# Eight-core CIN kernel: w0 on a second queue, b1 as host-laid rows, contiguous loads, chunk order, y2 in halves on 32-column tiles, tree folds

### What is the reference?

```python
B, D, F0 = 512, 16, 39
# x (B, 39, 16); w0 (39*39, 128); w1, w2 (39*128, 128); biases (128,)
x0 = xk = x
for w, b, fk in ((w0, b0, 39), (w1, b1, 128), (w2, b2, 128)):
    w = w.reshape(39, fk, 128)
    out = einsum('bid,bjd,ijs->bsd', x0, xk, w) + b[None, :, None]
    outs.append(out); xk = out
res = concatenate(outs[1:], axis=1)     # layers 1 and 2
return sum(res, axis=-1)                # (512, 256)
```

### What does the change do?

It does the following:

- The first two w0 parts are issued by ScalarE at its start; the last part by SyncE. The sums of w0 halves are made in five pieces. The buffer for z holds seven chunks, and layer 0 of group 0 takes all chunks for both tiles in turn.
- b1 is laid out by the host as 128 equal rows and loaded once to `b1t`, earlier in the queue; it enters as the addend of a lane of each tile's first VectorE quad. Before, two loads broadcast b1 from DRAM into the `slots` buffers. The first quad of a tile has three fields now, the others four.
- The loads of w0, x, x blocks, w1 and w2 read one contiguous run of DRAM each.
- The order of the quads is 0 to 9 in every tile, with a new split between ScalarE (S) and VectorE (V). The last two tiles are folded by three additions instead of one reduction; the last tile goes through h1 alone.
- y2 is made for 32 batch rows at a time, over four 32-column tiles of TensorE; the first half stands before the last g matmul. ScalarE copies two of the four partial sums, VectorE adds them in two levels, and each half is stored by itself.

```diff
 W0PARTS = [(0, 2), (2, 4), (4, NCH)]
+W0_BY_SCALAR = 2
+W0SUMS = [(0, 2, 0), (2, 4, 1), (4, 5, 2), (5, 6, 2), (6, NCH, 2)]
...
-WIDE = [min(QI, F - QI * k) for k in range(NQ)]
-
...
+SHORT = F - QI * (NQ - 1)
+WIDE = [SHORT] + [QI] * (NQ - 1)
+FIELD = [sum(WIDE[:k]) for k in range(NQ)]
+
+SPLIT = [
+    "SVSSVSVSVS",
+    "SVVSSVSSVS",
+    "SVSSSVVSSV",
+    "SVSSSVSVVS",
+    "SSVVSVSSSV",
+    "SVSSSSVSVV",
+    "SVSSSVVSVS",
+    "SVSVSSVSVV",
 ]
...
-NSUM = [len(s) - (1 if t < NT - 1 else 2) for t, s in enumerate(SQ)]
-BIAS = QI
-ACC = BIAS + 1
+VQ = [[k for k in range(NQ) if s[k] == "V"] for s in SPLIT]
+SQ = [[k for k in range(NQ) if s[k] == "S"] for s in SPLIT]
+
+NSUM = [len(s) - 1 for s in SQ]
+ACC = 0
 SUM = ACC + QI
 SLOTS = SUM + QI
+TREE = [NT - 2, NT - 1]
+HB = BC // 2
+HT = NT // 2
-ZRING = 4
-
-STEPS = [(t, k) for k in range(NQ) for t in range(TG)] + [(t, k) for t in range(TG, NT) for k in ORDER[t]]
+ZRING = NCH
+
+STEPS = [(t, k) for k in range(NQ) for t in range(TG)] + [(t, k) for t in range(TG, NT) for k in range(NQ)]
...
-INTO_G_STEP = [25, 32, 39, 50, 62, 69, 78]
+INTO_G_STEP = [25, 32, 39, 50, 62, 69, 76]
...
-L0_BOTH = 4
-
-LOADS = [('w1', 1), ('xc', 0), ('w1', 2), ('x', 0), ('w1', 3), ('x', 1), ('w1', 4), ('x', 2)]
+L0_BOTH = NCH
+
+LOADS = [('w1', 1), ('xc', 0), ('b1', 0), ('w1', 2), ('x', 0), ('w1', 3), ('x', 1), ('w1', 4), ('x', 2)]
...
-        w0ab = w0ab.rearrange("p (h c s) -> p h c s", h=2, c=NCH)
+        w0cols = [slice(2 * S * lo, 2 * S * hi) for lo, hi in W0PARTS]
...
-        bankl = bankv[len(V_AT) % RING]
+        banky = [bankh, bankv[len(V_AT) % RING]]
 
...
+        def run(dram, cols):
+
+            return dram[P * cols.start:P * cols.stop].rearrange("(p n) -> p n", p=P)
+
+        def x_run(g, lo, hi):
+
+            return run(xz, slice((g * XCH + lo) * GN, (g * XCH + hi) * GN)).rearrange("p (c n) -> p c n", n=GN)
+
+        def blocks_run(n):
+
+            width = TG * GC * BT
+            return run(xblocks, slice(n * width, (n + 1) * width)).rearrange("p (t n) -> p t n", t=TG)
 
...
-            c = slice(*W0PARTS[n])
-            wait(s_w0in[n], 16)
-            return engine.tensor_tensor(w0s[:, c, :], w0ab[:, 0, c, :], w0ab[:, 1, c, :], ALU.add)
+            lo, hi, part = W0SUMS[n]
+            c = slice(lo - W0PARTS[part][0], hi - W0PARTS[part][0])
+            halves = w0ab[:, w0cols[part]].rearrange("p (h c s) -> p h c s", h=2, s=S)
+            wait(s_w0in[part], 16)
+            return engine.tensor_tensor(w0s[:, lo:hi, :], halves[:, 0, c, :], halves[:, 1, c, :], ALU.add)
...
             sp.dma_start(fsel, xsel).then_inc(s_fsel, 16)
-            sp.dma_start(x[0][:, XA, :], xz[:, 0, XA, :]).then_inc(s_xa, 16)
-            for n, (lo, hi) in enumerate(W0PARTS):
-                sp.dma_start(w0ab[:, :, lo:hi, :], w0pq[:, :, lo:hi, :]).then_inc(s_w0in[n], 16)
-            sp.dma_start(x[0][0:LR, XC, :], xz[0:LR, 0, XC, :]).then_inc(s_xa, 16)
+            sp.dma_start(x[0][:, XA, :], x_run(0, XA, XA + 1)[:, 0, :]).then_inc(s_xa, 16)
+            for n in range(W0_BY_SCALAR, len(W0PARTS)):
+                sp.dma_start(w0ab[:, w0cols[n]], run(w0pq, w0cols[n])).then_inc(s_w0in[n], 16)
+            sp.dma_start(x[0][0:LR, XC, :], x_run(0, XC, XC + 1)[0:LR, 0, :]).then_inc(s_xlast, 16)
             sp.dma_start(b0c[:, :], b0rows).then_inc(s_first, 16)
             for n in range(2):
-                sp.dma_start(wf[:, columns(n)], w1[:, columns(n)]).then_inc((s_wfirst, s_win[0])[n], 16)
+                sp.dma_start(wf[:, columns(n)], run(w1, columns(n))).then_inc((s_wfirst, s_win[0])[n], 16)
             for what, n in LOADS:
                 if what == "w1":
                     load_w1(n)
                 elif what == "x":
                     load_x(1, n)
+                elif what == "b1":
+                    sp.dma_start(b1t[:, :], b1rows).then_inc(s_b1, 16)
                 else:
                     sp.dma_start(xc[:, :, :], xn).then_inc(s_xc, 16)
 
-            for s in s_sel:
-                sp.wait_ge(s, 1)
-            sp.wait_ge(s_xl, 1)
-            for p in range(2):
-                sp.dma_start(slots[p][:, BIAS, :], b1.partition_broadcast(P)).then_inc(s_const, 16)
-            sp.dma_start(b2r[:, :], b2.partition_broadcast(1)).then_inc(s_const, 16)
-
-            sp.dma_start(xblk[:, 0:TG, :], xblocks[:, 0:TG, :]).then_inc(s_xk[0], 16)
+            sp.dma_start(b2r[:, :], b2.partition_broadcast(1)).then_inc(s_b2, 16)
+
+            sp.dma_start(xblk[:, 0:TG, :], blocks_run(0)).then_inc(s_xk[0], 16)
             for n in range(len(XPARTS)):
                 load_x(2, n)
             for n in range(1, NG):
                 tiles = slice(n * TG, (n + 1) * TG)
...
-            sp.wait_ge(s_ya, 1)
-            sp.dma_start(y2, y2s[:, :]).then_inc(s_out, 16)
-
-            sp.wait_ge(s_out, 32)
+            for n in range(2):
+                sp.wait_ge(s_ya, n + 1)
+                sp.dma_start(y2[n * HB:(n + 1) * HB, :], y2s[n][:, :]).then_inc(s_out, 16)
+
+            sp.wait_ge(s_out, 48)
 
         @block.scalar
         def _(act):
+            for n in range(W0_BY_SCALAR):
+                act.dma_start(w0ab[:, w0cols[n]], run(w0pq, w0cols[n])).then_inc(s_w0in[n], 16)
...
             round_w1(0)
-            round_w1(1)
 
             act.wait_ge(s_first, 16)
             round_h0(0, 0)
             round_h0(0, 1)
+            round_w1(1)
             round_w1(2)
             round_w1(3)
...
-            act.wait_ge(s_y, 1)
-            nc.scalar.activation(y2l[:, :], bankh[BC:2 * BC, 0:S], ACT.Copy).then_inc(s_yl, 1)
+            for n in range(2):
+                act.wait_ge(s_y, n + 1)
+                for q in range(2):
+                    nc.scalar.activation(y2l[n][:, q, :], banky[n][q * HB:(q + 1) * HB, 0:S], ACT.Copy).then_inc(s_yl, 1)
 
         @block.vector
         def _(dve):
...
             def fold(t):
 
-                lanes = slots[t % 2][:, BIAS if t < NT - 1 else ACC:SLOTS, :]
-
-                dve.wait_ge(s_const, 16 * 3)
+                lanes = slots[t % 2]
+
                 dve.wait_ge(s_q, Q_AT[t, NSUM[t]] + 1)
                 dve.wait_ge(s_v, V_DONE[t, VQ[t][-1]])
+                if t in TREE:
+                    n = 2 * TREE.index(t)
+                    nc.vector.tensor_tensor(lanes[:, ACC:SUM, :], lanes[:, ACC:SUM, :], lanes[:, SUM:SLOTS, :],
+                                            ALU.add).then_inc(s_fp, 1)
+                    dve.wait_ge(s_fp, n + 1)
+                    nc.vector.tensor_tensor(lanes[:, 0:2, :], lanes[:, 0:2, :], lanes[:, 2:4, :], ALU.add).then_inc(s_fp, 1)
+                    dve.wait_ge(s_fp, n + 2)
                 if t:
 
                     dve.wait_ge(s_g, t)
-                nc.vector.tensor_reduce(h1[:, :], lanes.rearrange("p c s -> p s c"), AX.X, ALU.add).then_inc(s_f, 1)
+                if t in TREE:
+                    nc.vector.tensor_tensor(h1[:, :], lanes[:, 0, :], lanes[:, 1, :], ALU.add).then_inc(s_f, 1)
+                else:
+                    nc.vector.tensor_reduce(h1[:, :], lanes.rearrange("p c s -> p s c"), AX.X, ALU.add).then_inc(s_f, 1)
+
+            def add_half(n):
+
+                for q in range(2):
+                    dve.wait_ge(s_yl, 2 * n + q + 1)
+                    nc.vector.tensor_tensor(y2m[n][:, q, :], banky[n][(q + 2) * HB:(q + 3) * HB, 0:S], y2l[n][:, q, :],
+                                            ALU.add).then_inc(s_ym, 1)
+                dve.wait_ge(s_ym, 2 * n + 2)
+                nc.vector.tensor_tensor(y2s[n][:, :], y2m[n][:, 0, :], y2m[n][:, 1, :], ALU.add).then_inc(s_ya, 1)
...
+                        seed = prod[:, P_AT[t, 0] % PRODS, m * S:(m + 1) * S] if m < SHORT else b1t[:, :]
                         if n:
 
                             dve.wait_ge(s_v, V_DONE[t, VQ[t][n - 1]] - QI + m + 1)
                         nc.vector.scalar_tensor_tensor(
                             out=part, in0=bankv[v % RING][:, m * S:(m + 1) * S], scalar=xc[:, t, i:i + 1],
-                            in1=part if n else prod[:, P_AT[t, 0] % PRODS, m * S:(m + 1) * S],
+                            in1=part if n else seed,
...
-
-                t = NT - 1
-                o, moving = bankl[:, 0:BT * GC], xblk[:, t, :]
-
-                pe.wait_ge(s_v, QI * (len(V_AT) - RING + 1))
-                pe.wait_ge(s_const, 16 * 3)
-                nc.tensor.matmul(o, slots[t % 2][:, BIAS, :], moving, start=True, stop=False)
-
-                pe.wait_ge(s_s, S_AT[t, SQ[t][-1]] + 1)
-                for n in range(BIAS - WIDE[SQ[t][-1]], BIAS):
-                    nc.tensor.matmul(o, slots[t % 2][:, n, :], moving, start=False, stop=False)
-
-                pe.wait_ge(s_f, t + 1)
-                nc.tensor.matmul(o, h1[:, :], moving, start=False, stop=True).then_inc(s_g, 1)
-
+            def y2_half(n):
+
+                nc.tensor.matmul(banky[n][0:HB, 0:S], times_d[:, 0:HB], b2r[:, :], start=True, stop=False)
+                for i in range(F):
```

(128 more changed lines are left out.)

19 lines of the change are left out of this document (9 added, 10 removed), and 8 rows, old and new, of the table ORDER.

### What did one profiled run look like?

How to read it: one execution, slowest core, us unless ns; L and a number is a source line. 1 busy time by engine, 2 the same in 40 slices (tenths; PEclk the granted TensorE clock), 3 DMA queues, 4 the chain that set the end, 5 groups by cost and what they waited for, 6 DMA issues and landing times.

```text
span 100.1 us, 1576 instructions; the slowest of 8 cores (96.7 to 100.1 us)
## 1 busy us (share of the span) xinstructions
PE 89.2 (89%) x436; PEld 69.2 (69%) x436; DVE 70.1 (70%) x173; ACT 62.8 (63%) x214; POOL 56.1 (56%) x57
## 2 busy tenths in 40 slices
PE   6968799999789980899999999999999999997980
PEld 2557677768458840678888888788887888872970
DVE  0237479999999106997986809989889957986000
ACT  5400678998298980117588975978979989940010
POOL 6004545876404999707964998990882981860000
PEclk9999999999999998558999999999999999999999
DMA  2799999964489999994000000000000000000000
GB/s 57 120 227 290 301 316 331 339 87 16 49 302 303 358 352 325 322 322 185 0 0 3 7 0 0 0 0 0 3 3 0 0 7 0 0 0 0 13 0 13
DMA packets 5340, 11.64 MB, mean 116 GB/s; under 512 B 827, under 2 KB 2212, under 8 KB 5332
## 3 DMA queue, kind: packets, MB, share of 16 engines
q1 hardware_dynamic: 5332, 11.55, 39.6%
HBM read 11.48 MB, written 0.07 MB: 115 GB/s over the span
## 4 chain that ended last, share of the span: by engine, by line
PE 42%; issue 15%; POOL 12%; DMA 9%; ACT 8%; SPq 5%; DVE 5%; POOLq 1%; DVEq 0%
DMA wf<-in_w 9%; ACT prod L487 6%; PE banks L645 5%; PE banks L644 5%; POOL slots L635 5%; PE banks L648 5%; POOL slots L630 5%; PE bankh L669 5%; PE bankh L770 5%; DVE h L532 4%; PE bankv L644 4%; PE bankv L645 4%; PE bankv L648 4%; PE bankg L684 4%; SPq L372 2%
## 5 line engine op out<-in xcount | busy, mean ns | idle before, releaser
L487 ACT ACTIVATE prod<-banks,xc 128x128 f32<-128x128 f32 x181 | 50.1, 393 | 8.5 <-PE banks L648 8.1
L635 POOL TENSOR_TENSOR slots<-slots,prod 128x512 f32<-128x512 f32 (+1 forms) x23 | 27.8, 1211 | 3.2 <-ACT prod L487 1.3
L579 DVE SCALAR_TENSOR_TENSOR slots<-bankv,xc,slots 128x128 f32<-128x128 f32 x95 | 25.8, 341 | 0.3 <-PE bankv L648 0.2
L532 DVE TENSOR_REDUCE h<-slots 128x128 f32<-128x1152 f32 (+1 forms) x8 | 17.3, 2164 | 10.8 <-issue 5.5
L644 PE MATMUL banks<-wh,h0h 128*128 128x512 f32 (+1 forms) x48 | 22.2, 462 | 0.8 <-DVE wl L318 0.8
L645 PE MATMUL banks<-wl,h0h 128*128 128x512 f32 (+1 forms) x48 | 18.9, 394 | 0.0
L648 PE MATMUL banks<-wh,h0l 128*128 128x512 f32 (+1 forms) x48 | 18.7, 390 | 0.0
L669 PE MATMUL bankh<-z,w0s 128*128 128x256 f32 (+2 forms) x50 | 14.4, 374 | 2.3 <-POOL w0s L324 1.1
L630 POOL TENSOR_TENSOR slots<-prod 128x512 f32<-128x512 f32 x8 | 10.5, 1311 | 9.7 <-ACT prod L487 9.6
L644 PE MATMUL bankv<-wh,h0h 128*128 128x512 f32 (+1 forms) x32 | 14.8, 464 | 0.3 <-DVE wl L318 0.3
L350 POOL TENSOR_TENSOR z<-x 128x256 f32<-128x256 f32 x13 | 9.4, 732 | 9.0 <-DMA x<-in_xz 5.4
(11 more groups left out here) (60 smaller groups left out, 85.0 us busy)
## 6 DMA issues: line engine op xcount, KB each, us to landing
w2s<-in_w SPq DMA_DIRECT2D x4, 512.0 KB, 14.0
wf<-in_w SPq DMA_DIRECT2D x3, 512.0 KB, 8.7
x<-in_xz SPq DMA_DIRECT2D x3, 512.0 KB, 12.0
xblk<-in_xblocks SPq DMA_DIRECT2D x4, 320.0 KB, 19.9
x<-in_xz SPq DMA_DIRECT2D x3, 384.0 KB, 12.6
x<-in_xz SPq DMA_DIRECT2D x3, 256.0 KB, 12.4
prod<-in_w0pq SPq DMA_DIRECT2D x2, 256.0 KB, 5.0
wf<-in_w SPq DMA_DIRECT2D x2, 256.0 KB, 5.7
```

The lines of the kernel that those rows point to most:

```text
L487: a = nc.scalar.activation(to[:, lane], banks[S_AT[t, k] % RING][:, lane], ACT.Copy, scale=xc[:, t, i:i + 1])
L532: nc.vector.tensor_reduce(h1[:, :], lanes.rearrange("p c s -> p s c"), AX.X, ALU.add).then_inc(s_f, 1)
L579: nc.vector.scalar_tensor_tensor(out=part, in0=bankv[v % RING][:, m * S:(m + 1) * S], scalar=xc[:, t, i:i + 1], in1=part if n else prod[:, ...
L635: nc.gpsimd.tensor_tensor(sums[:, lanes], sums[:, lanes], second[:, lanes], ALU.add).then_inc(s_q, 1)
```

### How long did it take before?

| | before |
|---|---|
| time, median of 3 runs | 103.0 us (101.95 to 103.21) |
| the profiled execution's own time | 101.87 us |
| its span on the slowest core (core 2) | 100.1 us |
| spans of the cores | 96.7 us (core 5, clock 1.000) to 100.1 us (core 2, clock 0.966) |
| busy: TensorE, VectorE, ScalarE, GpSimd | 89%, 70%, 63%, 56% of the span |
| read from HBM | 11.48 MB |
| packets of the SyncE queue | 5332, 11.55 MB |

### What did the forecast say?

TensorE, busy 89% of the span, was taken to bound the kernel; its start, one hole and the tail could change. 103.0 - 4.5 (hole) - 0.7 (start) - 1.8 (tail) = 96.0 us, 8 times in 10 within 93.2 to 99.2.

### Faster or slower?

Faster: a run takes 6.9% less time than it did.

| | before | changed |
|---|---|---|
| time, median of 6 runs each | 102.69 us (101.95 to 103.51) | 95.2 us (94.95 to 95.94) |
| ratio | | 0.931, interval 0.924 to 0.938 |
| span of the slowest core | 100.1 us | 93.5 us |

A forecast was written before the change was run, and what follows sets the result against it.

The forecast's parts named there:

- the hole that the b1 loads made in the middle: After 20 us two b1 broadcasts hold the load queue some 7 us; host-laid rows remove the slump, counted 4.5 us.
- the start: Before the first quad: w0 issued earlier and summed in smaller parts, where VectorE waited 2.4 us; counted 0.7 us.
- the tail: After the last quad: half the y2 passes move under the last fold, the rest overlap over four tiles; counted 1.8 us.
- this chain: Group 2's operands come late: GpSimd waits 5.4 us, VectorE's fold is late, TensorE waits 3.2 us, its clock falls to 0.69.
- The forecast's two parts: Of the b1 gain on slow-clock cores: 3.2 us of TensorE waiting and about 2.4 us of slow clock.
- the wait ahead of the first g matmul: TensorE waits 3.2 us for VectorE's late fold; with b1 as host-laid rows this should go.
- the low clock: TensorE's granted clock of 0.69 over 36 to 44 us: 31% of 8 us, about 2.4 us, should go.
- each load of 64 KB: The two b1 broadcasts in the load queue, 64 KB each, together hold it for some 7 us.
- The late y2 half: At the end: as many passes as before, 2.3 us instead of 4.6 if the four 32-column tiles overlap.
- The final copies and additions: At the end, behind the last y2 pass: the longer final additions cost 0.4 us.
- the forecast's bound for no overlap: y2 passes in the tail: at 58 ns each, a half takes 4.6 us if the four tiles don't overlap.
- its slow case: No tile overlap, last g matmul delayed 1.5 us, half clock early, group 2's operands late: 105.5 us; chance of slower 0.01.

### Why was the prediction right, and where its terms were off?

The forecast was 96.0 us (93.2 to 99.2), as the sum of 4.5 us from the hole that the b1 loads made in the middle, 0.7 from the start and 1.8 from the tail. Measured were 95.2 us: 7.5 less than before instead of 7.0.

**The main cause: two broadcasts of b1 held the load queue.** With nothing changed but b1 as 128 host-laid rows, in the same two loads at the same place, the kernel fell from 102.75 to 97.58 us, ratio 0.9545. In the kernel before, the 256 packets of 512 bytes of the two broadcasts took 6 to 8.4 us from 20 us on, and the core's bandwidth fell from 339 to 87, 16 and 49 GB/s in three slices; as rows they took 1.4 to 2.8, and the slump was gone. The operands of group 2 stood behind them, so GpSimd, VectorE's fold and TensorE waited in turn, and TensorE's granted clock was 0.69 to 0.87 in 36 to 44 us on most cores. The forecast named this chain and sized it at 4.5 us; the run alone gave 5.2. On the mean of the cores, the first g matmul came 2.4 us earlier (40.5 to 38.1) and the stretch from there to the last quad became 1.4 us shorter (46.5 to 45.1), 3.8 us in all; the median time fell by more, as it goes by the slowest core. The forecast's two parts can be checked on core 2, on which they were counted. It gave 3.2 us to the wait ahead of the first g matmul; that wait did not go wholly, 0.7 us is left, and the first g matmul came 2.5 us earlier. It gave 2.4 us to the low clock; the stretch from there to the last quad became 2.5 us shorter (47.6 to 45.1). Core 5, which had the full clock before, had 45.0 us for that stretch already, as the forecast held. One reading was loose: the DMA engines' busy share was 0.6 in the first of the three slices and 0.4 in the other two only.

**A single broadcast did no such harm.** The forecast held each load of 64 KB to be slow. One broadcast at the early place in the changed kernel went through in 1.4 to 2.5 us and cost some 0.2 to 1.2 us. The two broadcasts of the kernel before, moved to that early place, held seven of eight cores for 3.5 to 5.7 us and made the kernel slower (104.64 against 102.55 us). So it was not the place. Two things are left, and no run separates them: that there are two in a row, and that they write into another buffer than the single one (rows of the host wrote into that same buffer in 1.4 to 2.8 us, so the buffer alone is not enough). Nor are the packets as such slow: with contiguous loads and the two broadcasts kept, one core's 256 packets took at most 27 ns each and were still spread over 6.5 us. What holds them, and why one core escaped when they stood earlier, stays open.

**The start was mis-sized, and its cause named wrongly in part.** The forecast counted 0.7 us for the start, from w0 issued earlier and summed in smaller parts. With w0 put back on SyncE's queue the changed kernel took 95.47 us, ratio 0.9315 against 0.9311: the second queue gives nothing that shows. The Trainium skill says so for loads in general (*DMA: Bandwidth & Descriptors*, "Issuing engines are not separate DMA queues"): issuing from several engines only saves the time on the sequencer. The trace agrees, with the first quad at 11.4 us either way. The start did move, by 1.3 us on the mean of the cores (12.8 to 11.45). Of this the five pieces and the chunk order account for some 0.7: with three pieces, four chunks and w0 on SyncE's queue put back, the first quad starts 0.73 us later (means of cores 4 to 7). The rest is not taken apart; kernels with the old start differ among themselves by 0.4 us (12.4 to 12.8). But little of it arrives. Against the kernel with b1 rows alone the first quad is 0.9 us earlier and the last quad ends 0.25 us earlier, and the start 0.73 us later cost 0.35 us at the end, which is within the spread of the four cores. A likely place where it is lost is where TensorE isn't the limit: in the changed kernel VectorE is busy 8.00 of the 8 us from 22 to 30 on six of eight cores, and GpSimd 8.00 of the 8 us from 30 to 38 on all.

**The low clock came back and cost nothing that shows.** The forecast took the clock's loss as gone. In the profiled execution of the changed kernel all eight cores have a granted clock of 0.81 to 0.85 in 22 to 30 us, and six of them 0.81 to 0.88 from 30 to 38. It is not the change that brings it: in another execution of the same kernel cores 4 to 7 kept 1.00 from 22 to 38 us, with a mean span of 92.5 us against 92.8. With w0 on SyncE's queue all eight cores kept 1.00 there, with 92.9 us. So no more than 0.3 us of span shows for the low clock of that stretch. On six cores TensorE had idle time in it, which the slower matmuls filled (on core 0, 7.56 us busy at 0.85, 6.40 at 1.00); on the two others it was busy all 8 us, and their first g matmuls, at 36.5 and 36.8 us, are the earliest all the same.

**The tail held.** Counted were 1.8 us, measured 2.1 (12.0 to 9.9 us from the last quad to the end, on every core within 0.1). The late y2 half took 2.38 us, where 2.3 were estimated against 4.55 before. The final copies and additions went from 0.6 to 1.3 us, 0.3 more than counted. The last store, now of half the rows, ended 0.46 us sooner behind the last addition, which the forecast had not counted; without it the tail would have given 1.65 us. That the tiles must rotate is shown: with the same matmuls, dealt in runs of ten to each tile, a half took 7.48 us (96 ns a pass), the last g matmul had to wait for the early half, and the spans of cores 0 to 3 rose from 92.1 to 93.3 us to 101.7 to 102.6. So the forecast's bound for no overlap, 58 ns a pass, was too kind, and its slow case with it: it let the early half delay the last g matmul by 1.5 us where that run shows 4.4 (on core 0 the fold ended at 85.8 us and the matmul started at 90.25). The Trainium skill (*TensorE: Matmul & The Clock Gate*, "Why this matters for your kernels") states 2.38 times for three matmuls with outputs of 32 partitions in distinct column groups; no run here has three, and four in rotation give 7.48 / 2.38 = 3.1 times over the same tiles in turn.

**Contiguous loads gave nothing.** The forecast left them out of the sum. Alone on the kernel before they measured 103.06 against 102.75 us (ratio 0.994 to 1.028).

By the runs the sum reads 5.2 (b1), 2.1 (tail) and 0.2 to 0.3 (start and order), 7.5 in all. b1 gave 0.7 us more and the tail 0.3 more than counted, and the start 0.4 to 0.5 less; that these partly made up for each other is luck. Of the 0.8 us by which the time lies under the forecast, 0.3 stand in the kernel before, which took 102.7 us over six runs and not 103.0.

### What carries over to other kernels?

Look for slices in which the bandwidth falls while loads stand issued in the queue: what lies first behind the bytes moved so far is the suspect, however small it is, and its cost is that of whatever stands behind it. Look at the issue times too: a low slice can also mean that the issuing engine itself waited, as SyncE did for 9.8 us ahead of the one low slice (112 GB/s at 29 us) that was left with b1 as rows. Before counting a gain at the start in full, look for a later window in which another engine is busy all the time; here 0.9 us of start left 0.25 us. Small accumulating matmuls should rotate over column tiles; here the order alone was worth a factor of three in their time.

### What was not expected of the hardware?

- Two broadcasts in a row of one DRAM row of 512 bytes to 128 partitions took 3.5 to 8.4 us on 23 of the 24 cores of three kernels, among them one (6.5 us) on which no packet took more than 27 ns, and 1.3 us on the last; a single one, into another buffer, took 1.4 to 2.5 us.
- Matmul passes of 128 columns follow each other every 96 ns in one 32-column tile, every 58 ns over two 64-column tiles in rotation, and every 30.5 ns over four 32-column tiles in rotation.
- A granted clock of 0.81 to 0.85 over 8 us on all cores shows as no more than 0.3 us of mean span; VectorE was busy 7.4 to 8.0 of these 8 us.
